# Query projections for two batches at once, and key copies in halves, in a PixArt-like block on one core

## The chip, the core and the metric

The kernel runs on one core of a Trainium2 chip. The metric is the device time of one execution in microseconds (us). The engines are PE (TensorE), DVE (VectorE), ACT (ScalarE) and POOL (GpSimd); SP (SyncE) issues almost all of the DMAs. All five run their own streams of instructions and meet at semaphores.

## The reference

Two transformer layers over 8 batches of 112 tokens, 256 channels, 16 heads of 16 channels, with 375 context tokens per batch. Layer 0 is a cross attention with adaptive norms. Layer 1 is a modulated self attention, a second cross attention and an MLP.

```python
# layer 0
xq, xkv = ada_ln(x, cond, Wss_q), ada_ln(ctx, cond, Wss_kv)
q = xq @ Wq + bq;  k, v = split(xkv @ Wkv + bkv)
x = x + softmax(q k^T / 4) v @ Wp + bp
# layer 1
q, k, v = split(modulate(layer_norm(x)) @ qkv_w + qkv_b)
x = x + gate_msa * (softmax(q k^T / 4) v @ self_o_w + self_o_b)
q = layer_norm(x, g, b) @ q_w + q_b;  k, v = split(ctx @ kv_w + kv_b)
x = x + softmax(q k^T / 4) v @ cross_o_w + cross_o_b
x = x + gate_mlp * (gelu(modulate(layer_norm(x)) @ mlp_w1 + mlp_b1) @ mlp_w2 + mlp_b2)
```

## The kernel before

The work is cut into 24 attentions, here called batches: 0 to 7 are layer 0, 8 to 15 the self attention, 16 to 23 the second cross attention; 24 to 31 are the MLP's. `SEQ` gives the order in which attentions are worked off. Every engine's whole order is written out by hand in a table of tokens (PE_ORDER, DVE_ORDER, ACT_ORDER, POOL_ORDER, SP_ORDER). A token is a letter, a batch and a part, with a PSUM bank behind @; six banks go round for everything but the score units.

The letters on PE, in the order in which a cross batch needs them: T transposes its context (line 518), K projects its keys in two halves of eight heads (K5 and K5.1, line 529), V its values (540), X transposes its normed tokens (549), Q projects its queries (561). A self batch has Z (self keys, also line 561) and W (self values, 572) instead of T, K and V. Then F: first scores (585 for a cross batch, one head per token, 16 tokens; 592 for a self batch, 4 tokens), of which DVE takes the row maxima (963). N transposes the maxima (600). S: scores again, transposed, with the maxima taken off inside the product (620), ACT makes exponentials of them (757), P multiplies with values (640), in four groups per cross batch. 1, 2 and 3 are the tail of a batch (654, 659, 666): transposes and output projection. H, G, M, J, A and B prepare modulations and biases. D and E are the MLP (677, 687).

Products of scores are made exact to fp32 with bf16 parts: a projection is evicted in fp32 (a query or self key job by ACT at 827, into `job_full`; keys by ACT at 795 and DVE at 993), and POOL splits it into three bf16 parts (a job at 1174 to 1180 in four steps, into `job_part`; keys at 1165 and 1167, into `k_parts`). Six DMAs from SP's queue then copy the parts into a stack, in which the six products of parts lie on 96 partitions: `load_keys` (1308) into one of 4 key stacks (`k_stack`), `load_job` (1327) into one of 5 query stacks (`q_stack`) or 3 self key stacks (`k_self_stack`). There are two job buffers, and a job's split waits until the job two earlier has landed. A stack is free when the scores of the batch that last used it are done. SP's other copies in this stretch are context loads (1288, two DMAs each), weights (1252, 1260), biases (1271, 1275) and gates (1336).

POOL also copies five staged weights into an order by head dimension (`stage_ordered`, 1129) and makes the norms (1153 to 1159). Exponentials lie in 8 probability buffers.

## Time and profile before

| | us |
|---|---|
| median of 3 runs | 445.24 |
| lowest and highest run | 442.92, 450.93 |
| profiled execution | 443.11 |
| its span (first to last instruction) | 441.2 |
| PE busy in the span | 409.0 (93%) |
| DVE, ACT, POOL busy | 264.1, 237.3, 225.9 |

The span is a little shorter than the time of the same execution, since the time holds start and end as well. Times within a trace count from the span's start. Busy time holds neither waits nor the issuing of DMAs; PE's is that of pipelined matmuls, so the time that one more of them costs is read from one start to the next. "x8" in a row of PE is a count of records; an fp32 matmul leaves two.

### The profile page before, as it was taken

The page shows a single profiled execution, that of the slowest core. Times are in us where ns is not written, and L with a number is a line of the kernel's source. Part 1 is how long each engine was busy: PE and PEld are TensorE (multiplying, and loading weights), DVE is VectorE, ACT ScalarE, POOL GpSimd, SP SyncE. Part 2 cuts the span into 40 slices and gives each one's busy share as a digit, 9 for nine tenths or more (in the row PEclk, how much of TensorE's full clock was granted, in tenths as well). Part 3 has the DMA queues.
Part 4 walks back from the last instruction along what each step waited for, and adds up shares of the span by engine and source line. Part 5 has one row for each costly group of instructions (what it writes and reads, how often), then busy time and mean ns, then how long its engine had stood idle before and what let it go on. Part 6 is the DMA issues. An engine that isn't in the chain of part 4 may idle for free.

```text
span 441.2 us, 12452 instructions
## 1 busy us (share of the span) xinstructions
PE 409.0 (93%) x4421; PEld 307.1 (70%) x4421; DVE 264.1 (60%) x697; ACT 237.3 (54%) x542; POOL 225.9 (51%) x383
## 2 busy tenths in 40 slices
...
GB/s 229 196 209 250 246 208 133 205 55 131 107 157 133 129 167 92 139 43 72 100 151 148 34 128 57 111 118 85 196 46 3 147 28 2 22 104 57 24 25 24
...
## 3 DMA queue, kind: packets, MB, share of 16 engines
...
q10 hardware_dynamic: 1340, 0.29, 0.3%
...
## 4 chain that ended last, share of the span: by engine, by line
PE 74%; SPq 6%; DVE 6%; DMA 5%; issue 3%; POOL 3%; ACT 1%; ACTq 0%; DVEq 0%; POOLq 0%
PE bank L640 10%; PE bank L620 10%; PE bank L529 8%; PE bank L585 8%; PE bank L540 8%; PE bank L687 6%; PE bank L677 6%; SPq L1327 5%; PE bank L561 5%; PE bank L666 4%; DVE nmax L963 3%; DMA q_stack<-nm_t 2%; PE bank L654 2%; PE bank L518 2%; PE bank L572 2%
## 5 line engine op out<-in xcount | busy, mean ns | idle before, releaser
L963 DVE TENSOR_REDUCE nmax<-bank 112x1 f32<-112x375 f32 x256 | 119.3, 538 | 11.4 <-PE bank L585 11.0
L757 ACT ACTIVATE prob<-bank 125x448 f32<-125x448 f32 (+1 forms) x168 | 86.0, 547 | 28.7 <-PE bank L620 27.1
L585 PE MATMUL bank<-k_stack,q_stack 96*128 96x375 bf16 x256 | 60.6, 322 | 5.0 <-issue 1.8
L620 PE MATMUL bank<-q_stack,k_stack 99*128 99x112 bf16 x768 | 59.8, 213 | 1.9 <-DMA q_stack<-nm_t 1.1
L620 PEld LDWEIGHTS bank<-q_stack,k_stack 99*128 99x128 bf16 x768 | 44.8, 98 | 19.2 <-issue 7.2
L1153 POOL TENSOR_SCALAR x_veps<-x_mv 112x1 f32<-112x1 f32 x32 | 7.4, 231 | 72.4 <-DVE x_mv L956 71.5
L1159 POOL TENSOR_SCALAR x_norm<-x_tokens,x_mv,x_rstd 112x256 f32<-112x256 f32 x32 | 39.5, 1235 | 6.9 <-PE bank L549 3.6
L640 PE MATMUL bank<-prob,v_tokens 125*17 125x112 f32 x1136 | 39.3, 261 | 0.0
L585 PEld LDWEIGHTS bank<-k_stack,q_stack 96*128 96x128 bf16 x256 | 22.7, 97 | 21.2 <-issue 12.4
L1165 POOL CAST k_parts<-k_rest 128x375 bf16<-128x375 f32 x32 | 16.0, 499 | 40.2 <-DVE k_rest L993 40.1
L993 DVE SCALAR_TENSOR_TENSOR k_rest<-bank,bias_channels,k_parts 128x375 f32<-128x375 f32 x32 | 19.2, 604 | 28.0 <-ACT k_parts L795 27.9
L757 ACT ACTIVATE late_space<-bank 125x448 f32<-125x448 f32 (+1 forms) x56 | 28.7, 546 | 11.7 <-PE bank L620 11.6
L795 ACT ACTIVATE k_parts<-bank,bias_channels 128x375 bf16<-128x375 f32 x32 | 18.5, 577 | 27.6 <-PE bank L529 27.5
L827 ACT ACTIVATE job_full<-bank,bias_channels 128x112 f32<-128x112 f32 x64 | 19.1, 352 | 24.0 <-PE bank L561 23.8
L640 PEld LDWEIGHTS bank<-prob,v_tokens 125*17 125x17 f32 x1136 | 24.8, 97 | 9.1 <-issue 3.8
L1174 POOL CAST job_part<-job_full 128x224 bf16<-128x224 f32 x32 | 12.2, 381 | 32.4 <-DMA q_stack<-job_part 14.7
L1167 POOL TENSOR_TENSOR k_parts<-k_rest,k_parts 128x375 bf16<-128x375 f32 x32 | 27.2, 851 | 2.6
L842 ACT ACTIVATE k_stack<-bank,bias_channels 128x224 f32<-128x224 f32 x32 | 14.4, 449 | 23.7 <-PE bank L677 23.7
L1037 DVE TENSOR_TENSOR prob<-bank,k_stack 128x256 f32<-128x256 f32 x7 | 3.0, 425 | 38.9 <-PE bank L687 23.5
L687 PE MATMUL bank<-late_space,k_stack 128*128 128x256 f32 x112 | 25.1, 381 | 1.1 <-ACT k_stack L842 1.0
L677 PE MATMUL bank<-weights,late_space 128*128 128x224 f32 x128 | 25.7, 354 | 0.0
L529 PE MATMUL bank<-ctx_t,weights 128*128 128x375 f32 x64 | 24.4, 519 | 1.2 <-ACT ctx_t L784 0.8
...
## 6 DMA issues: line engine op xcount, KB each, us to landing
k_stack<-k_parts SPq DMA_DIRECT2D x96, 187.5 KB, 4.0
q_stack<-job_part SPq DMA_DIRECT2D x144, 56.0 KB, 2.4
...
k_self_stack<-job_part SPq DMA_DIRECT2D x48, 56.0 KB, 2.0
...
```

Source lines behind the costliest of these rows:

```text
L529: last = pe.matmul(bank[:, 0:L], w[:, c, n * P:(n + 1) * P], sh.ct[CI[i] % 2][:, c, :], start=c == 0, stop=c == CH - 1)
L540: last = pe.matmul(bank[0:KT, (t % 2) * C:(t % 2 + 1) * C], sh.ct[CI[i] % 2][:, c, t * KT:(t + 1) * KT], sh.wkv[i // B][:, c, C:2 * C], st ...
L561: last = pe.matmul(bank[:, m * T:(m + 1) * T], sh.wq[i // B][:, c, at + m * P:at + (m + 1) * P], xt[:, c, :], start=c == 0, stop=c == CH - 1)
L585: last = pe.matmul(bank[:, 0:L], sh.q[0:DEEP, slot, k * T:k * T + P], sh.k_st[CI[i] % N_KST][0:DEEP, k, 0:L], start=True, stop=True)
L620: last = pe.matmul(sh.score_t[n % 2][:, j * T:(j + 1) * T], stored, sh.q[:, POS[i] % N_Q, h * T:(h + 1) * T], start=True, stop=True)
L640: last = pe.matmul(pv[32 * j:32 * j + D + 1, a * T:(a + 1) * T], v, sh.prob[(UNIT0[i] + u) % N_PROB][0:rows, j * T:(j + 1) * T], start=t = ...
L677: last = pe.matmul(bank[:, 0:2 * T], sh.w1[:, c, m * P:(m + 1) * P], sh.xtm[:, c, 2 * p * T:2 * (p + 1) * T], start=c == 0, stop=c == CH - 1)
L687: last = pe.matmul(bank[:, 0:C], sh.hid[:, m, q * P:(q + 1) * P], sh.w2[:, m, :], start=m == 0, stop=m == NH - 1)
L757: act.activation(sh.prob[n % N_PROB][0:rows, :], sh.score_t[n % 2][0:rows, 0:GH * T], ACT.Exp, scale=SCALE).then_inc(sg.exp_done, 1)
L963: dve.tensor_reduce(nmax[:, k:k + 1], bank[0:T, 0:L], AX_X, ALU.max, negate=True).then_inc(free, 1)
L1159: pool.tensor_scalar(sh.xn[j][:, :], sh.x[:, b, :], sh.mv[:, j, 0:1], sh.rstd[:, j:j + 1], ALU.subtract, ALU.mult).then_inc(sg.xn_done, 1)
L1167: pool.tensor_tensor(kp[:, 2, n, :], sh.kr[:, n, :], kp[:, 1, n, :], ALU.subtract).then_inc(sg.split_done, 1)
```

## The change

Batches 2i and 2i+1 form a pair. Their normed tokens go side by side into one buffer, and one job projects 224 columns: 16 jobs of queries and self keys instead of 32. A query stack holds a pair, its two batches interleaved by head (`column`), in 3 slots, a self key stack in 2 slots; there are 2 pair buffers of tokens, and a single job buffer (`N_JOB`), of twice the size. `load_job` still issues six DMAs per job, each of twice the bytes.

The copy of a batch's keys becomes two: `load_keys(i, n)` issues six DMAs for half n (the even heads or the odd ones), as soon as that half is split, and a first score waits for its own half alone. The key stacks stay 4. Probability buffers go from 8 to 6, self values from 3 to 2. The copies of staged weights move from POOL to ACT.

All order tables are new. `SEQ` puts the batches of a pair near each other: 0, 3, 1, 2, 8, 9, 5, 4, 10, 11, 6, 7, 12, 13, 16, 17, 15, 14, 19, 18, 20 to 23.

```diff
-QB = H * T + P - T
+QB = 2 * H * T + P - T
-N_KST, N_V, N_Q, N_SELF, N_PROB, N_XT, N_CTX, N_GATE, N_BANK = 4, 3, 5, 3, 8, 3, 3, 2, 6
-SEQ = [0, 1, 3, 2, 8, 4, 9, 10, 5, 11, 6, 16, 12, 7, 17, 14, 13, 18, 15, 22, 19, 20, 21, 23]
+N_KST, N_V, N_SV, N_PROB, N_CTX, N_GATE, N_BANK, N_Q, N_SELF, N_XT, N_JOB = 4, 3, 2, 6, 3, 2, 6, 3, 2, 2, 1
+SEQ = [0, 3, 1, 2, 8, 9, 5, 4, 10, 11, 6, 7, 12, 13, 16, 17, 15, 14, 19, 18, 20, 21, 22, 23]
...
+def pair(i):
+    return i - i % 2
...
+def column(i, h):
+    return (2 * h + i % 2) * T
...
     def projection(f):
...
-                last = pe.matmul(bank[:, m * T:(m + 1) * T], sh.wq[i // B][:, c, at + m * P:at + (m + 1) * P], xt[:, c, :],
+                last = pe.matmul(bank[:, 2 * m * T:2 * (m + 1) * T], sh.wq[i // B][:, c, at + m * P:at + (m + 1) * P], xt[:, c, :],
...
     def first_scores(f):
...
-            pe.wait_ge(sg.k_in[CI[i] % N_KST], 16 * NTERM * (CI[i] // N_KST + 1))
+            pe.wait_ge(sg.k_in[CI[i] % N_KST][k % CH], 16 * NTERM * (CI[i] // N_KST + 1))
...
+    def stage_ordered(n):
+        act.wait_ge(sg.w_in[STAGED[n]], 16)
...
+            last = act.activation(out, source, ACT.Copy)
...
     def split_job(f):
...
-        wait(pool, sg.job_in[j % 2], 16 * NTERM * (j // 2))
+        wait(pool, sg.job_in[j % N_JOB], 16 * NTERM * (j // N_JOB))
...
-    def load_keys(i):
+    def load_keys(i, n):
...
-        sp.wait_ge(sg.split_done, max(POOL_NO["K", i, n] for n in range(CH)) + 1)
+        sp.wait_ge(sg.split_done, POOL_NO["K", i, n] + 1)
         for t, w in enumerate(TERMS_K):
-            sp.dma_start(sh.k_st[ci % N_KST][t:DEEP:NTERM, :, 0:L], sh.kp[ci % 2][:, w, :, :]).then_inc(sg.k_in[ci % N_KST], 16)
+            sp.dma_start(sh.k_st[ci % N_KST][t:DEEP:NTERM, n::CH, 0:L], sh.kp[ci % 2][:, w, n, :]).then_inc(sg.k_in[ci % N_KST][n], 16)
...
     def load_job(f):
...
+            o = order[at[i] - ring]
+            sp.wait_ge(sg.st_psum, max(UNIT0[x] + units(x) for x in (o, o + 1)))
         sp.wait_ge(sg.job_step, 4 * (job_split_no(f) + 1))
         for t, w in enumerate(terms):
-            sp.dma_start(dest[t:DEEP:NTERM, 0:H * T].rearrange("d (h x) -> d h x", h=HC),
-                         sh.part[j % 2][:, w, :, :]).then_inc(sg.job_in[j % 2], 16)
+            sp.dma_start(dest[t:DEEP:NTERM, at[i] % ring, 0:2 * H * T].rearrange("d (h x) -> d h x", h=HC),
+                         sh.part[j % N_JOB][:, w, :, :]).then_inc(sg.job_in[j % N_JOB], 16)
```

**SP's queue in the head.** Before, from the second query job on: the jobs are Q1, Q3 and Q2, with the keys of batches 1 and then 3 between them (`k_parts` are the split keys, `job_part` a split job, x6 the six DMAs of a group).

```order
L1327 DMA q_stack<-job_part1 16x8x224 x6
L1260 DMA late_space<-in_L1_xcond_ada_w_dram 128x1536
L1327 DMA q_stack<-job_part0 16x8x224 x6
L1308 DMA k_stack<-k_parts1 16x16x375 x6
L1252 DMA wqkv1<-in_L1_xcond_qkv_w_dram 128x2x256
L1252 DMA wo1<-in_L1_xcond_self_o_w_dram 128x2x256
L1327 DMA q_stack<-job_part1 16x8x224 x6
L1288 DMA ctx_tokens1<-in_ctx_1024_dram 112x768
L1288 DMA ctx_tokens1<-in_ctx_1024_dram 13x768
L1308 DMA k_stack<-k_parts0 16x16x375 x6
```

After, from the first pair (Q0 and Q1) on:

```order
L1345 DMA q_stack<-job_part0 16x8x448 x6
L1279 DMA late_space<-in_L1_xcond_ada_w_dram 128x1536
L1329 DMA k_stack<-k_parts1 16x8x375 x6
L1329 DMA k_stack<-k_parts0 16x8x375 x12
L1307 DMA ctx_tokens0<-in_ctx_1024_dram 112x768
L1307 DMA ctx_tokens0<-in_ctx_1024_dram 13x768
L1271 DMA wqkv1<-in_L1_xcond_qkv_w_dram 128x2x256
L1345 DMA q_stack<-job_part0 16x8x448 x6
L1317 DMA k_self_stack<-k_stack 3x3600 x2
```

A group of keys has half the heads (16x8 rows of 375 instead of 16x16), a job rows of 448 instead of 224. Between the first and the second pair of queries now stand three half groups of keys: the second half of batch 3 and both halves of batch 1.

**PE between the first scores of batch 0 and its scores.** Before, from the rest of F0 on (L585 first scores, L540 values, L529 keys, L600 maxima, L620 scores):

```order
L585 MATMUL bank<-k_stack,q_stack 128x375 x12
L540 MATMUL bank<-weights,ctx_t 125x256 x4
L529 MATMUL bank<-ctx_t,weights 128x375 x4
L540 MATMUL bank<-weights,ctx_t 125x256 x2
L600 MATMUL bank<-ident_bf,nparts 48x112
L489 MATMUL bank<-late_space,silu_t 8x256 x4
L485 MATMUL bank<-late_space,silu_t 8x256 x8
L518 MATMUL bank<-ident,ctx_tokens 128x125 x6
L498 MATMUL bank<-ident,late_space 128x128 x2
L620 MATMUL bank<-q_stack,k_stack 128x112 x12
```

After (L603 first scores, L547 keys, L618 maxima, L638 scores):

```order
L603 MATMUL bank<-k_stack,q_stack 128x375 x16
L507 MATMUL bank<-late_space,silu_t 8x256 x4
L503 MATMUL bank<-late_space,silu_t 8x256 x8
L547 MATMUL bank<-ctx_t,weights 128x375 x4
L536 MATMUL bank<-ident,ctx_tokens 128x125 x3
L618 MATMUL bank<-ident_bf,nparts 48x112
L603 MATMUL bank<-k_stack,q_stack 128x375 x11
L638 MATMUL bank<-q_stack,k_stack 128x112 x4
L603 MATMUL bank<-k_stack,q_stack 128x375
L638 MATMUL bank<-q_stack,k_stack 128x112 x4
L603 MATMUL bank<-k_stack,q_stack 128x375 x2
L638 MATMUL bank<-q_stack,k_stack 128x112 x8
```

Keys and values of batch 3 no longer stand between F0 and N0, the keys of batch 2 do, and ahead of the first score unit there are now eleven first scores of other batches: one of batch 1, ten of batch 3.

**SP's queue from K5 to the next jobs.** Before, from the keys of batch 5 on: K5, a weight, Q10, K6, Q5, Z10, K16.

```order
L1308 DMA k_stack<-k_parts1 16x16x375 x6
L1260 DMA late_space<-in_L1_xcond_mlp_w2_dram 128x4x256
L1327 DMA q_stack<-job_part1 16x8x224 x6
L1308 DMA k_stack<-k_parts0 16x16x375 x6
L1327 DMA q_stack<-job_part1 16x8x224 x6
L1327 DMA k_self_stack<-job_part0 16x8x224 x6
L1308 DMA k_stack<-k_parts1 16x16x375 x6
```

After, K5's two half groups are followed by a context and a weight; from there on the rows are both half groups of K4 (x12), Q8, a context, a weight, Z8, both half groups of K6, a context, a weight and Q4.

```order
L1329 DMA k_stack<-k_parts1 16x8x375 x12
L1345 DMA q_stack<-job_part0 16x8x448 x6
L1307 DMA ctx_tokens0<-in_ctx_1024_dram 112x768
L1307 DMA ctx_tokens0<-in_ctx_1024_dram 13x768
L1279 DMA late_space<-in_L1_xcond_mlp_w2_dram 128x4x256
L1345 DMA k_self_stack<-job_part0 16x8x448 x6
L1329 DMA k_stack<-k_parts0 16x8x375 x12
L1307 DMA ctx_tokens1<-in_ctx_1024_dram 112x768
L1307 DMA ctx_tokens1<-in_ctx_1024_dram 13x768
L1279 DMA late_space<-in_L1_xcond_mlp_w2_dram 128x4x256
L1345 DMA q_stack<-job_part0 16x8x448 x6
```

Each batch's keys are two groups, and all jobs go through the one buffer `job_part0`, a Z directly behind its Q but for a context and a weight.

## Rows read from the trace of the kernel before

**Rows 1.** Page: engines' busy time; chain by engine; the score units' group.
```profile
PE 409.0 (93%) x4421; PEld 307.1 (70%) x4421; DVE 264.1 (60%) x697; ACT 237.3 (54%) x542; POOL 225.9 (51%) x383
...
PE 74%; SPq 6%; DVE 6%; DMA 5%; issue 3%; POOL 3%; ACT 1%; ACTq 0%; DVEq 0%; POOLq 0%
...
L620 PE MATMUL bank<-q_stack,k_stack 99*128 99x112 bf16 x768 | 59.8, 213 | 1.9 <-DMA q_stack<-nm_t 1.1
```

**Rows 2.** One stretch of 20 us: its length, busy time of each engine, PE clock, DMA share, GB/s.
```profile
40.00:60.00 20.00, 15.45 (x90) 8.66 (x90) 19.47 (x48) 4.79 (x10) 16.84 (x28) 0.91 0.99 247
```

**Rows 3.** Timeline of SP's queue in the head: start, duration (us), line, copies.
```profile
23.56 4.52 SPq L1308 DMA_DIRECT2D k_stack<-k_parts  x6
...
30.69 0.91 SPq L1288 DMA_DIRECT2D ctx_tokens<-in_ctx_dram  x2
...
33.61 3.79 SPq L1327 DMA_DIRECT2D q_stack<-job_part  x6
...
48.15 3.94 SPq L1308 DMA_DIRECT2D k_stack<-k_parts  x6
...
53.36 3.83 SPq L1327 DMA_DIRECT2D q_stack<-job_part  x6
```

**Rows 4.** Timeline of PE in the head: start, duration, line, operation, idle time before.
```profile
39.96 0.80 PE L585 MATMUL bank<-k_stack,q_stack 96*128 96x375 bf16 x4 [1.85 <-issue]
...
45.56 1.96 PE L540 MATMUL bank<-weights,ctx_t 128*125 128x256 f32 x8
47.36 2.69 PE L529 MATMUL bank<-ctx_t,weights 128*128 128x375 f32 x8
49.89 1.02 PE L540 MATMUL bank<-weights,ctx_t 128*125 128x256 f32 x4
53.28 0.29 PE L600 MATMUL bank<-ident_bf,nparts 112*48 112x112 bf16 x1 [2.37 <-DVE nparts L979]
...
58.75 0.57 PE L620 MATMUL bank<-q_stack,k_stack 99*128 99x112 bf16 x8 [0.79 <-DMA q_stack<-nm_t]
```

**Rows 5.** Timeline of DVE in the head: the maxima of batch 0.
```profile
40.32 7.36 DVE L963 TENSOR_REDUCE nmax<-bank 112x1 f32<-112x375 f32 x16
```

**Rows 6.** Timeline of SP's queue later.
```profile
157.14 4.84 SPq L1327 DMA_DIRECT2D q_stack<-job_part  x6
162.07 4.09 SPq L1327 DMA_DIRECT2D k_self_stack<-job_part  x6
...
186.13 0.58 SPq L1336 DMA_DIRECT2D gate_self<-gate_rows  x1
```

**Rows 7.** Timeline of PE: the first scores of batch 11.
```profile
167.73 0.95 PE L592 MATMUL bank<-k_self_stack,q_stack 96*128 96x112 bf16 x16 [2.14 <-issue]
```

**Rows 8.** Stretches of 2 us behind that wait, columns as in rows 2.
```profile
168.00:170.00 2.00, 1.94 (x19) 1.51 (x17) 1.75 (x4) 0.00 (x0) 1.32 (x2) 0.83 0.67 215
170.00:172.00 2.00, 2.00 (x8) 1.52 (x7) 1.80 (x8) 0.36 (x1) 0.00 (x0) 0.50 0.38 90
172.00:174.00 2.00, 2.00 (x10) 1.42 (x9) 0.21 (x2) 0.37 (x1) 0.80 (x2) 0.81 0.36 85
```

**Rows 9.** Timeline of PE in a dense stretch.
```profile
103.88 0.77 PE L640 MATMUL bank<-prob,v_tokens 125*17 125x112 f32 x24
104.58 0.37 PE L620 MATMUL bank<-q_stack,k_stack 99*128 99x112 bf16 x4
104.79 1.10 PE L561 MATMUL bank<-x_t,wqkv 128*128 128x112 f32 x8
105.73 0.60 PE L654 MATMUL bank<-ident,pv_sb 128*112 128x128 f32 x4
```

**Rows 10.** Chain that ended last, in order of time, in the MLP: start, us, what.
```profile
409.89 6.05 PE bank L677 x32
```

**Rows 11.** Copies by form: count, KB each, median us to landing.
```profile
q_stack<-job_part SPq DMA_DIRECT2D x144, 56.0 KB, 2.4
```

**Rows 12.** POOL by line and shape: a longer step of a split.
```profile
L1176 POOL TENSOR_TENSOR job_rest<-job_full,job_part 128x224 f32<-128x224 f32 x32 | 19.9, 622 | 2.6
```

More of the change, by code:

```diff
@@ L163 @@
[L163 to L166 removed]
+R0 r0 w0 L0 K0 R3 K0.1 L1 R2 L3 R1 K3 Q0 K3.1 L2 K1 o0 K1.1 R5 b0 b1 Q2 b3 b2 R4 w1 K2 K2.1 R6 L8 L5 b5 K5 K5.1 R7 L9
@@ L167 @@
+K4 K4.1 L4 Q8 L11 b4 L7 b7 Z8 K6 K6.1 L10 Q4 L6 b6 K7 K7.1 Q10 b8 b9 w2 Z10 Q6 b10 b11 K16 K16.1 L13 L17 K17 L12 L16
+Q12 b12 b13 Z12 K17.1 L14 Q16 L19 L18 K19 K19.1 L15 Q14 Z14 K18 K18.1 b17 b16 Q18 b15 b18 b19 L21 b21 b14 L24 K20
+K20.1 L25 L20 b20 Q20 L22 b22 K21 K21.1 L23 b23 Q22 K22 K22.1 K23 K23.1 L27 L26 L29 L28 L30 L31 b30 b24 b29 b28 b26
+b25 b27
 """
 SP_ORDER = """
[L170 to L171 removed]
@@ L172 @@
-g11 Q12 Q7 g12 Z12 g14 Q17 c20 c19 K17 K18 c21 Q14 Z14 g13 K22 c23 Q13 Z13 K19 Q18 Q15 g15 Z15 Q22 Q19 K20 Q20 K21 Q21
-K23 Q23 x2 x6 x3 x4 x5 m0 x7 x0 x1 y0 y2 y1 y4 y3 y5 y6
+l0 c0 l2 h0 l3 l19 l1 c3 o1 o2 o3 h3 l4 l20 c1 c2 l5 K0 l10 K0.1 l21 c5 l7 l12 l22 K3 l13 c4 Q0 l14 K3.1 K1 K1.1 c6 l6
+Q2 o4 l8 l9 K2 l11 K2.1 G0 c7 g8 g9 l15 K5 K5.1 c16 l16 K4 K4.1 Q8 c17 l17 Z8 K6 K6.1 c19 l18 Q4 K7 c18 K7.1 Q10 Z10
+g10 g11 Q6 K16 K16.1 c20 K17 g12 g13 Q12 Z12 K17.1 Q16 c21 K19 K19.1 Q14 c22 Z14 K18 g15 K18.1 Q18 g14 c23 K20 K20.1
```

316 lines of the change are left out of this document (154 added, 162 removed).

## Prediction

> **What bounds the kernel now.** I read the page's table of engines and its chain first: PE is busy for 93% of the span and carries 74% of the chain, SP's queue 6% [rows 1]. So PE's work is the floor, and what else counts is where PE stands still. In the table of 20 us stretches PE is full but for the start, the end, 40 to 60 us, where it is busy for 15.45 at a clock of 0.91 [rows 2], and a short stand around 167 us.
>
> In both places SP is the cause. Its queue in the head runs without a gap from 23.56 us to the copy at 53.36 [rows 3], and F0, the first scores of batch 0, starts at 39.96 after 1.85 us of waiting, 2.6 us behind the end of Q0's copy (33.61 plus 3.79) [rows 3, 4]. At 167.73 PE has waited 2.14 us for the first scores of batch 11, whose self keys (the copy at 162.07) stood behind the one at 157.14 [rows 6, 7]. The clock pays a second time: after that wait two microseconds show a granted clock of 0.50, the lower of the two levels, between slices of 0.83 and 0.81, so that about 1.7 us of work go lost [rows 8].
>
> What a copy costs SP is the row to look at twice. Six key copies of 187.5 KB take 3.94 us to issue, six query copies of 56 KB take 3.79 to 3.83 [rows 3]: 3.3 times the bytes, and 3% more time. A gate copy, 112 rows, takes 0.58 alone [rows 6]. SP pays by the DMA, not by the byte.
>
> **The change, part by part.**
>
> *Projections in pairs.* 32 jobs of four matmuls 112 columns wide become 16 jobs of 224. One job now takes PE 0.94 us (104.79 to 105.73) [rows 9]. The MLP's first product has the shape of the new one (128x128 by 224, fp32): x32 in 6.05 us [rows 10], so eight records, one paired job, take 1.51. PE saves 32 x 0.94 - 16 x 1.51 = 30.1 - 24.2 = 5.9 us, on the path as everything on PE is. **-5.9**.
>
> *Copies per DMA.* Pairing takes 16 groups of six DMAs off SP (32 jobs to 16), halving the key copies adds 16 groups. The total stays at 48 groups, but it shifts: the cross batches, which open the kernel, need keys first, and now each needs two groups before its first scores are complete. No row shows a half copy. Bounds for a group of six: 3.8 us, as the query copies (56 KB in 256 rows; a half copy has 94 KB in 128); and 3.0, from two context copies in 0.91 us, some 0.46 each plus a gap [rows 3]. The gate's 0.58 lies nearer the upper end [rows 6]. I take **3.6 for six half copies, 3.8 for six of a pair**, between the single query's 3.8 and the key's 3.94.
>
> The Trainium skill has a rule that speaks for the change: "DMA: Bandwidth & Descriptors", section "Issuing engines are not separate DMA queues", says that the time a sequencer needs to initiate a DMA "is usually small relative to the DMA itself". By it the halves would cost SP next to nothing and the time would be that of the first rival below. The trace disagrees: 3.79 us go into issuing what then lands in a median of 2.4 [rows 3, 11].
>
> *The head.* SP's order after the change, walked with these prices. The first half of K0 can start about 2.7 us earlier than the whole did, at 20.9 (an estimate, one half's matmuls and split not waited for). Single loads take 0.52 (five of them from 28.08, where the first key group ends, to 30.69), a context 0.95 with its gap, the two loads of line 1275 2.0 (31.60 to 33.61) [rows 3]. So: K0.0 4.2 (the first group took 4.52, not 3.9 [rows 3]), a weight 0.5, K0.1 3.8, four biases 2.1, a context 0.95, two weights 1.0, line 1275 2.0, K3.0 3.6, a weight and a context 1.5, the pair Q0 and Q1 3.8: issued by 44.3, and F0 at 46.9 with the 2.6 us of before. Behind it a weight 0.55, then K3.1, K1.0 and K1.1 (10.8), 1.5 for a context and a weight, the pair Q2 and Q3 3.8: issued by 60.95, landed at 63.5. What PE has between is F0, whose maxima pace it at 7.36/16 = 0.46 us each on DVE [rows 5], the A products, K2, N0 and one score of batch 1: N0 is due at about 57, and then **PE waits at F3.0 for the second pair**, some 6 us. In PE's order ten scores of batch 3 stand ahead of S0, on four banks, so that DVE's 0.46 paces them: S0 at 63.5 + 3.4 = 66.9, against 58.75 [rows 4]. Ahead of S0 PE will have done more than before: 11 scores more (1.8) and both halves of K2 (2.53, [rows 4], 47.36 to 49.89), less a context transpose, a token transpose and one product (0.9), 3.4 in all. Head: 66.9 - 58.75 - 3.4 = **+4.7**. The 2.37 us that PE waited ahead of N0 [rows 4] go into this: whatever N0 gains from the staging copies leaving POOL, F3.0 waits for SP.
>
> *The stall at F11 goes*, with its slow clock, as batch 11's keys come with batch 10's: 2.14 + 1.7 = **-3.8** [rows 7, 8].
>
> *The new waits behind S0.* From K5 to Q4 the SP queue holds six half groups (21.6), three pair groups (11.4), three contexts and three weights (4.8). It starts 4.5 us behind PE's K5 (an estimate: one half's matmuls 1.3, its eviction and split 3.2). There is one job buffer: Z8's split can't start until Q8 has landed (2.4), and a paired split takes about 3.4 on POOL (four steps, of 0.62 for the longer ones at 224 elements [rows 12], bounds 2.0 and 4.0), less what SP does meanwhile (1.6): about 4 us in which SP waits. With the landing: 21.6 + 11.4 + 4.8 + 4.5 + 4.0 + 2.3 = 48.6 us. PE's work from K5 to F5 is eight key halves (1.27 each, 10.1), three values (1.80 + 0.9, 8.1) [rows 4], four jobs (6.0), and some 50 pieces like those of rows 9 (score units of 0.21, value groups of 0.70, transposes, tails), 17: 41.3, with the small waits between them about 43.4. **5.2 late**, in part at F8, the rest at F5. From F5 to F10: K7's halves 7.2, a context 1.0, Q10 3.8, landing and split 5.7, Z10 3.8, landing 2.3, from 2.3 ahead of F5: 21.5, against 18.8 of PE's (32 scores at DVE's 0.46, and the rest). **2.7 late.** The same walk at the other places: Q6 0.7, Z12 0.2, Z14 1.9, and K21's second half 0.7, whose cover is ten microseconds against a chain of evict, split, issue and landing. Together **+11.3**, and the two waits of over 2 us (F5, F10) bring the slow clock of rows 8 twice, **+3.4**. Walked the same way, the old order loses 1.1 us behind S0, so the method does not make waits by itself.
>
> *Answered alike, at nothing:* six instead of eight probability buffers (all idle time ahead of PE's score units is 1.9 us now, most of it for the maxima's copy [rows 1], so buffers are not what they wait for); staging copies on ACT, as they lie in the head, where PE waits for SP; maxima rows written with a stride, the same bytes in one DMA.
>
> **Sum**, on the profiled execution's 443.1 us (441.2 of span and 1.9 around it, 2.1 below the median of the runs): 443.1 - 5.9 + 4.7 - 3.8 + 11.3 + 3.4 = 452.8, that is **453**. With halves at 3.8: head 5.7, waits 13.6: 456. With 3.0: head 1.7, waits 5.1, one slow clock: 442.
>
> **Rivals.**
>
> *Half copies issue in half the time* (1.9 for six, 0.32 each). Then F0 waits for PE alone, S0 comes near 61 (head -1.1), and only Z14's wait of 1.6 is left: 443.1 - 5.9 - 1.1 - 3.8 + 1.6 = **434**. For it: the new orders then have almost no wait in them. Against: bytes fall by 3.3 from keys to queries, and issue time by 3% [rows 3].
>
> *SP is not behind when the burst comes.* The head's longer stand gives its queue time to drain; if it takes up K5's half as soon as that is split, the waits at F8 and F5 (5.2) and one slow clock go: 452.8 - 6.9 = **446**. For it: POOL and ACT, which feed it, have room there. Against: the 48.6 are mostly issue time, not waiting.
>
> *The other side, clearly slower: landing counts twice.* With one job buffer, each Z copy waits for its Q copy's landing, the split, its own issue and its own landing. A pair's copy carries twice the bytes of a copy that lands in 2.4 [rows 11]; if it lands 0.8 later, and the halves too, the waits at F8, F10, F12 and F15 grow by as much each way, and the walk gives 21.8 instead of 13.6 with groups of 3.8: 456 + 8 = **464**, with 3.6 **461**. It decides from about 0.5 us of later landing.
>
> **How the numbers follow.** The forecast with its price bounds (447 to 458) has 0.55; SP in time, or halves at about 3.0 (441 to 447), 0.22; the cheap halves (433 to 441) 0.13; the late landing (458 to 464) 0.10. The range leaves out the ends of the last two: 437 to 462. A measurement tells about 2% from no change: below 436.3 faster, above 454.1 slower. Faster: most of the third case, 0.12. The forecast case lies on both sides of 454.1, somewhat more of it below; with the second case and the rest, the same 0.48, slower 0.40.
>
> **What would show it.** In the changed kernel's profile: six half copies in 3.4 to 3.8 us on SP; PE idle for about 6 us ahead of the first score of batch 3 and S0 near 67; no wait at F11; waits for the query copies at F5 and F10, each followed by a slice at 0.50; the paired projection at 1.5 us per job. I am wrong if a half group issues in under 3 us, if SP stands idle ahead of F5, or if PE turns out to wait for POOL's splits rather than for SP.

## The result, and the profile after

The changed kernel took 469.23 us (median of three runs, 467.98 to 472.95), the kernel before 445.24 (442.92 to 450.93): a ratio of 1.0585, interval 1.0432 to 1.0738. It is slower, by more than twice what was forecast, and outside the range. The profiled execution took 467.98, with a span of 465.8.

The page answers to [rows 1]: engines, and the chain by engine.

```profile
PE 419.4 (90%) x4293; PEld 308.1 (66%) x4293; DVE 263.6 (57%) x697; ACT 236.4 (51%) x520; POOL 208.1 (45%) x309
...
PE 65%; SPq 12%; DMA 8%; DVE 5%; issue 4%; POOL 3%; ACT 1%; ACTq 0%; DVEq 0%; POOLq 0%
```

PE is busy for 10.4 us more although it has less to do, and stands 14 us more. In the chain the shares of SP's queue (6% to 12%) and of DMA (5% to 8%) took what PE lost.

SP's queue in the head, to set beside [rows 3] (L1329 is the copy of half a key, L1345 that of a pair):

```profile
20.23 3.90 SPq L1329 DMA_DIRECT2D k_stack<-k_parts  x6
...
34.36 3.86 SPq L1329 DMA_DIRECT2D k_stack<-k_parts  x6
...
40.66 3.84 SPq L1345 DMA_DIRECT2D q_stack<-job_part  x6
44.55 0.59 SPq L1279 DMA_DIRECT2D late_space<-in_L_xcond_ada_w_dram  x1
45.18 12.89 SPq L1329 DMA_DIRECT2D k_stack<-k_parts  x18
...
59.66 3.77 SPq L1345 DMA_DIRECT2D q_stack<-job_part  x6
```

Six half copies take as long to issue as six of a pair, 3.8 to 3.9. The two pairs are issued by 44.50 and 63.43; the walk had 44.3 and 60.95.

PE in the head, to set beside [rows 4] (L579 projection of a pair, L603 first scores, L638 scores):

```profile
43.93 3.35 PE L579 MATMUL bank<-x_t,weights 128*128 128x224 f32 x8 [2.26 <-ACT x_t L844]
53.49 5.76 PE L603 MATMUL bank<-k_stack,q_stack 96*128 96x375 bf16 x16 [6.20 <-issue]
...
71.59 3.97 PE L603 MATMUL bank<-k_stack,q_stack 96*128 96x375 bf16 x10 [4.55 <-DMA q_stack<-job_part]
75.35 0.58 PE L638 MATMUL bank<-q_stack,k_stack 99*128 99x112 bf16 x4
```

F0 (the first scores of batch 0) starts at 53.49, 9.0 us behind the end of its copies' issue. The row names no releaser, but the last of the six copies landed 9.5 us after its own issue began at 43.9, just ahead of F0. S0 (the first score unit of batch 0) starts at 75.35 instead of 58.75: 16.6 us of the 24.9 that the profiled execution lost are gone by then. Two pieces of the chain, in order of time, show late landings: a DMA of query weights landed 8.88 us and the last copy of the pair Q2 8.71 us after its issue began. ACT's staging copies waited for the first, and through ACT PE did (the 2.26 us at 43.93); F0 then waited longer for its own copies. F3.0, the first score of batch 3, waited for the second.

```profile
32.41 8.88 DMA k_self_stack<-in_L_xcond_q_w_dram
...
62.83 8.71 DMA q_stack<-job_part
```

The stretches of 20 us that answer to [rows 2] have a DMA share of 1.10 and 0.66, and PE's clock at 0.68 and 0.67. The share alone does not tell the two kernels apart: before it was 0.99 from 40 to 60 us, and there the last copies of the groups issued from 33 to 57 us landed 2.5 to 4.1 us after their issue had ended.

```profile
40.00:60.00 20.00, 11.34 (x36) 5.55 (x36) 8.75 (x23) 3.90 (x9) 11.24 (x18) 0.68 1.10 226
60.00:80.00 20.00, 15.45 (x94) 7.72 (x90) 11.55 (x29) 4.31 (x8) 1.35 (x2) 0.67 0.66 144
```

Later, where [rows 6, 7] had the stall of F11, SP's queue and PE (L610 first scores of a self attention):

```profile
134.26 3.81 SPq L1345 DMA_DIRECT2D q_stack<-job_part  x6
...
143.32 3.77 SPq L1345 DMA_DIRECT2D k_self_stack<-job_part  x6
147.19 8.45 SPq L1329 DMA_DIRECT2D k_stack<-k_parts  x12
...
157.32 3.90 SPq L1345 DMA_DIRECT2D q_stack<-job_part  x6
```

```profile
145.33 1.50 PE L547 MATMUL bank<-ctx_t,weights 128*128 128x375 f32 x4 [1.72 <-ACT ctx_t L811]
149.06 2.76 PE L610 MATMUL bank<-k_self_stack,q_stack 96*128 96x112 bf16 x32 [2.23 <-DMA k_self_stack<-job_part]
165.11 2.38 PE L603 MATMUL bank<-k_stack,q_stack 96*128 96x375 bf16 x7 [4.37 <-DMA q_stack<-job_part]
```

F8 waits 2.23 for its self keys and F5 4.37 for its queries; F11 does not wait. The self keys' copy starts at 143.32, after SP has stood 3.6 us for their split, which had to wait for Q8's landing; from there to F5's queries SP has no gap. F8's keys then landed 1.7 us after their issue, F5's queries 3.8: a context and a weight stand directly ahead of them, and the DMA share is above 1. Stretches of 2 us at and behind these two waits, as in [rows 8]:

```profile
150.00:152.00 2.00, 2.00 (x20) 1.65 (x19) 2.00 (x5) 0.00 (x0) 1.86 (x3) 0.50 0.62 159
152.00:154.00 2.00, 2.00 (x5) 1.18 (x5) 1.90 (x7) 0.78 (x2) 1.81 (x4) 0.50 0.32 81
154.00:156.00 2.00, 2.00 (x5) 0.81 (x5) 0.62 (x3) 0.57 (x1) 1.29 (x2) 0.50 0.59 153
...
160.00:162.00 2.00, 0.74 (x7) 0.42 (x5) 0.42 (x1) 1.01 (x2) 0.25 (x1) 1.00 1.10 287
162.00:164.00 2.00, 0.00 (x0) 0.00 (x0) 0.00 (x0) 0.00 (x0) 0.00 (x0) 0.82 1.04 224
...
166.00:168.00 2.00, 2.00 (x13) 1.33 (x12) 2.00 (x6) 0.10 (x1) 1.86 (x3) 0.50 0.92 229
168.00:170.00 2.00, 2.00 (x25) 1.13 (x22) 1.83 (x5) 1.42 (x3) 1.92 (x3) 0.50 0.85 195
```

Where before one whole slice stood at the lower level (1.2 GHz), here three follow F8's wait and two F5's. Ahead of F8's three PE had also stood 1.72 us for a context, at 145.33. From S0 to the MLP's first product the two kernels read, before and after:

```profile
58.75:383.30 324.55, 317.32 (x3926) 234.68 (x3927) 215.82 (x559) 199.00 (x457) 166.82 (x280) 0.99 0.46 104
```

```profile
75.35:408.90 333.55, 317.61 (x3825) 232.57 (x3824) 217.16 (x562) 192.64 (x426) 153.24 (x216) 0.97 0.36 94
```

9.0 us longer: PE's idle time grows from 7.2 to 15.9, and its busy time stays the same, though the forecast took 9.3 us of work out of it; the mean clock falls from 0.99 to 0.97. In slices of 2 us, busy time multiplied by what the clock lacks of 1.00 comes to 1.7 us before and 10.4 after: 3.0 behind F3.0's wait, 3.3 behind F8's, 2.5 behind F5's, 1.6 at 272 us. Behind this stretch little moves (57.9 us to the span's end before, 56.9 after).

### The profile page after: what moved, and what is told of

The parts are those of the page before. It is cut to its first block, busy times and chain, and to the rows that moved or that the text cites. A ratio compares the mean times of both kernels' runs of the same rounds, so it can differ in the third digit from the quotient of the medians.

```text
span 465.8 us, 12060 instructions
## 1 busy us (share of the span) xinstructions
PE 419.4 (90%) x4293; PEld 308.1 (66%) x4293; DVE 263.6 (57%) x697; ACT 236.4 (51%) x520; POOL 208.1 (45%) x309
## 4 chain that ended last, share of the span: by engine, by line
PE 65%; SPq 12%; DMA 8%; DVE 5%; issue 4%; POOL 3%; ACT 1%; ACTq 0%; DVEq 0%; POOLq 0%
PE bank L603 9%; PE bank L659 9%; PE bank L638 9%; PE bank L547 6%; SPq L1345 6%; PE bank L558 5%; PE bank L706 5%; PE bank L696 5%; SPq L1329 5%; DMA q_stack<-job_part 4%; PE bank L685 4%; PE bank L579 4%; DVE nmax L992 2%; PE bank L673 2%; DMA k_self_stack<-in_L_xcond_q_w_dram 2%
## 5 line engine op out<-in xcount | busy, mean ns | idle before, releaser
L992 DVE TENSOR_REDUCE nmax<-bank 112x1 f32<-112x375 f32 x256 | 121.6, 539 | 36.3 <-PE bank L603 35.5
L776 ACT ACTIVATE prob<-bank 125x448 f32<-125x448 f32 (+1 forms) x150 | 77.3, 544 | 48.4 <-PE bank L638 44.6
L603 PE MATMUL bank<-k_stack,q_stack 96*128 96x375 bf16 x256 | 67.1, 353 | 19.5 <-DMA q_stack<-job_part 9.3
L638 PE MATMUL bank<-q_stack,k_stack 99*128 99x112 bf16 x768 | 61.5, 216 | 0.4 <-ACT prob L776 0.3
L638 PEld LDWEIGHTS bank<-q_stack,k_stack 99*128 99x128 bf16 x768 | 47.0, 99 | 17.6 <-issue 6.7
L1186 POOL CAST k_parts<-k_rest 128x375 bf16<-128x375 f32 x32 | 15.9, 497 | 78.7 <-DVE k_rest L1022 78.7
L603 PEld LDWEIGHTS bank<-k_stack,q_stack 96*128 96x128 bf16 x256 | 24.1, 102 | 40.5 <-issue 24.0
L776 ACT ACTIVATE late_space<-bank 125x448 f32<-125x448 f32 (+1 forms) x74 | 38.5, 545 | 17.3 <-PE bank L638 16.6
L659 PE MATMUL bank<-prob,v_tokens 125*17 125x112 f32 x1024 | 37.2, 264 | 0.5 <-ACT late_space L776 0.4
L547 PE MATMUL bank<-ctx_t,weights 128*128 128x375 f32 x64 | 27.9, 571 | 3.6 <-ACT ctx_t L811 3.6
L1195 POOL CAST job_part<-job_full 128x448 bf16<-128x448 f32 x16 | 9.2, 572 | 47.8 <-DMA q_stack<-job_part 24.4
L659 PEld LDWEIGHTS bank<-prob,v_tokens 125*17 125x17 f32 x1024 | 22.7, 98 | 9.9 <-issue 5.8
L854 ACT ACTIVATE job_full<-bank,bias_channels 128x224 f32<-128x224 f32 x32 | 12.6, 445 | 31.4 <-PE bank L579 24.1
```

What stands on the lines that cost most here:

```text
L547: last = pe.matmul(bank[:, 0:L], w[:, c, n * P:(n + 1) * P], sh.ct[CI[i] % 2][:, c, :], start=c == 0, stop=c == CH - 1)
L603: last = pe.matmul(bank[:, 0:L], sh.q[0:DEEP, slot, o:o + P], sh.k_st[CI[i] % N_KST][0:DEEP, k, 0:L], start=True, stop=True)
L638: last = pe.matmul(sh.score_t[n % 2][:, j * T:(j + 1) * T], stored, sh.q[:, Q_AT[pair(i)] % N_Q, column(i, h):column(i, h) + T], start=Tru ...
L659: last = pe.matmul(pv[32 * j:32 * j + D + 1, a * T:(a + 1) * T], v, sh.prob[(UNIT0[i] + u) % N_PROB][0:rows, j * T:(j + 1) * T], start=t = ...
L776: act.activation(sh.prob[n % N_PROB][0:rows, :], sh.score_t[n % 2][0:rows, 0:GH * T], ACT.Exp, scale=SCALE).then_inc(sg.exp_done, 1)
L992: dve.tensor_reduce(nmax[:, k:k + 1], bank[0:T, 0:L], AX_X, ALU.max, negate=True).then_inc(free, 1)
```

## The experiments

Three theories. **A**: SP's issue time, 0.6 us per DMA whatever its bytes, sets the new waits, in the head too. **B**: in the head it is the DMA engines that are full; a copy lands once what was issued ahead of it has moved, and the new order puts more bytes ahead of F0 and S0. **C**: the low clock is a cost of its own, since a wait of some microseconds is paid a second time behind it. Starts such as S0 are read from one execution each. Two kernels with the same order in the head, head2 and head2_q, have S0 at 72.66 and 69.70, so a difference of up to 3 us between two of them proves nothing by itself.

*In the head: bytes or issue time?*

**keys_whole**: whole keys again, in the new order.

```
-            sp.dma_start(... k_st[...][t:DEEP:NTERM, n::CH, 0:L], kp[ci % 2][:, w, n, :])
+        if n == 0:
+            return
...
+            sp.dma_start(... k_st[...][t:DEEP:NTERM, :, 0:L], kp[ci % 2][:, w, :, :])
```

> The changed kernel with each batch's keys copied whole again: six DMAs of 187.5 KB when the second half is split, instead of twice six of 93.8 KB. Same bytes, 96 DMAs (16 groups, some 61 us) less on SP. Theory A (SP's queue: what counts is 0.6 us of issue per DMA): the waits behind S0 that a late query copy ends (2.2 us at the first scores of batch 8, 4.4 at those of batch 5) go, with the slow clock behind them; F0 comes from 53.5 to 46 to 47 us, since one group and the half group of batch 3 no longer stand ahead of the first pair: 448 to 453 us. Theory B (in the head the 16 DMA engines are full and a copy lands when the bytes issued ahead of it have moved): F0 gains only the 560 KB of batch 3's half, some 2.5 us; the second pair has the same bytes ahead, so S0 stays near 75: 455 to 462 us.

481.4 us, 1.0864 (1.0800 to 1.0927) of before. Sixteen groups fewer to issue, and 12 us slower than the changed kernel. F0 came 5.3 us earlier (48.21), but S0 only 1.1 (74.24): the first score of batch 1 now waits for the end of its whole key, and batch 3's for their pair, whose last copy landed at 70.4.

```profile
64.14 0.47 PE L603 MATMUL bank<-k_stack,q_stack 96*128 96x375 bf16 x1 [4.26 <-DMA q_stack<-job_part]
70.47 3.97 PE L603 MATMUL bank<-k_stack,q_stack 96*128 96x375 bf16 x10 [5.86 <-DMA q_stack<-job_part]
```

The wait that the first row puts down to a query copy is for K1, which landed then. A as the single cause falls: the new order needs the halves. B's time (455 to 462) was missed as well, and F0 lies nearer to A's 46 to 47 than to B's 51. The rest of the 12 us was lost behind S0 (D0, the MLP's first product, at 422.0 instead of 408.9), where PE stood 23.6 us instead of 15.9; why is open.

**loads_behind**: bulk loads put behind the pair that they stood ahead of.

```
-K3 l13 c4 Q0 l14 K3.1 K1 K1.1 c6 l6 Q2 o4
+K3 Q0 l13 c4 l14 K3.1 K1 K1.1 Q2 c6 l6 o4
```

> The changed kernel with the first half of the modulation weights (768 KB) and one context load (375 KB) issued behind the first pair of queries instead of ahead of it, and another context (375 KB) and a weight (256 KB) behind the second pair. Nothing else changes. Theory A (issue time): three or four DMAs of some 0.6 us less ahead of each pair: F0 2.3 us earlier, the first score of batch 3 some 3.5 earlier, 464 to 466 us. Theory B (bytes ahead, at the 0.25 MB per us that the head moves): F0 4.5 us earlier (49), the first score of batch 3 at 66 or as early as the maxima of batch 0 let it, 458 to 463 us.

465.1 us, 1.0494 (1.0428 to 1.0560). F0 starts at 49.05, as B said (A: 51.2): the pair Q0 was issued only 0.3 us earlier, but its last copy landed 4.0 us after its issue instead of 8.9. The whole time lies in A's range (464 to 466) and not in B's (458 to 463). Part of the gain then goes into the wait for the context that was put behind; DVE, which normalizes it, holds F0's maxima up:

```profile
49.05 1.46 PE L603 MATMUL bank<-k_stack,q_stack 96*128 96x375 bf16 x4
54.28 5.01 PE L603 MATMUL bank<-k_stack,q_stack 96*128 96x375 bf16 x12 [3.77 <-DVE bias_rows L1029]
```

**extra_load**: one useless load of 768 KB ahead of the pair Q0, the converse.

```
-K3 l13 c4 Q0
+K3 l13 c4 l23 Q0     (l23: 768 KB of contexts into the key stack that the fourth key waits for)
```

> The changed kernel with one more DMA in SP's queue just ahead of the first pair of queries: 768 KB of context, of no use, into a key stack that is not yet in use. Theory A (SP's issue time bounds the head): one DMA more, 0.6 to 1.3 us; F0 at 54 to 55, S0 at 76. Theory B (the DMA engines are full there, and a copy lands when the bytes ahead of it have moved): at 0.25 MB per us the first pair lands 3 us later, F0 at 56.5, and the second too, as nothing empties the queue between: first score of batch 3 at 74.5, S0 at 78 to 78.5, the whole 470 to 472 us.

470.3 us, 1.0584 (1.0515 to 1.0654), in time no different from the changed kernel. F0 came 5.1 us later, where B had 3 and A 1; S0 at 78.4, as B said (A: 76), which is 3.0 later and by itself no more than two executions can differ. What stands out is that the bytes held SP up too: the pair's six DMAs, 3.84 us in the changed kernel, took 9.12 to issue.

```profile
42.16 0.62 SPq L1299 DMA_DIRECT2D k_stack<-in_ctx_dram  x1
42.83 9.12 SPq L1352 DMA_DIRECT2D q_stack<-job_part  x6
```

**head_order**: the first half of the modulation weights (l13) behind the pair Q0, the pair Q2 ahead of their second half (l14), of half a key and of a context.

```
-K3 l13 c4 Q0 l14 K3.1 K1 K1.1 c6 l6 Q2 o4
+K3 c4 Q0 l13 K3.1 K1 Q2 l14 K1.1 c6 l6 o4
```

> The changed kernel with another order of SP's queue in the head alone: the first half of the modulation weights (768 KB) behind the first pair of queries, and the second pair ahead of the second half of them, of batch 1's second key half, of a context and of a weight. The context that DVE needs ahead of F0's maxima stays where it was. Theory B (a copy lands when the bytes issued ahead have moved): the first pair lands some 3 us earlier (F0 at 50), the second is issued 5 to 7 us earlier with 1.9 MB less ahead of it and lands before the maxima of batch 0 are transposed, so that the wait of 4.6 us ahead of the first score of batch 3 goes: S0 at 67 to 69 instead of 75.4, and 458 to 462 us. Theory A (issue time alone): F0 1.2 us earlier, the second pair 5 to 7 us earlier: S0 at 69 to 70, 461 to 464 us. If neither bounds the head (another wait, on DVE or ACT, takes over): within 2 us of the changed kernel.

469.9 us, 1.0603 (1.0546 to 1.0660). The pair Q2 landed at 64.7, 7 us earlier, and the wait moved to what it had passed: the products with the modulation weights, which stand ahead of F3 in PE's order, wait 11 us. S0 came at 80.1, 4.7 later, where both theories had it 5 to 8 earlier.

```profile
68.72 1.45 PE L507 MATMUL bank<-late_space,silu_t 128*8 128x256 f32 x6 [11.21 <-DMA late_space<-in_L_xcond_ada_w_dram]
```

**head2**: these products behind F1.1, and both halves of their weights and half a key of batch 1 behind the pair Q2.

```
-K3 l13 c4 Q0 l14 K3.1 K1 K1.1 c6 l6 Q2 o4        PE: F0.15 A1 A0 K2 ... F3.15 F1.1
+K3 c4 Q0 K3.1 K1 Q2 l13 K1.1 l14 c6 l6 o4        PE: F0.15 K2 ... F3.15 F1.1 A1 A0
```

> The changed kernel with the two modulation products that need the 1.5 MB of modulation weights moved on PE (and their reading on DVE) from ahead of the maxima of batch 0 to behind the first score units, and in SP's queue the second pair ahead of both halves of those weights and of batch 1's second key half. No instruction is added or taken away. Theory B: the 2 MB no longer stand ahead of the two pairs; F0 at 50 to 51, the second pair lands near 61, where the maxima of batch 0 are just done, S0 at 66 to 68 instead of 75.4, and the whole at 459 to 462 us. Theory A (issue time): F0 at 52, the second pair 5 to 6 us earlier (66), S0 at 70, 463 to 465 us. If neither: 467 us or more.

468.8 us, 1.0570 (1.0510 to 1.0629). F0 at 50.55, no wait at F3; the copies of the pair Q2 land in a median of 2.3 us where the changed kernel's took 5.3 (copies issued from 54 to 59 us here, from 59 to 64 there):

```profile
q_stack<-job_part SPq DMA_DIRECT2D x6, 112.0 KB, 2.3
```

```profile
q_stack<-job_part SPq DMA_DIRECT2D x6, 112.0 KB, 5.3
```

But S0 needs one more DMA, the 10.5 KB of maxima, issued by ACT at 64.14, behind the bulk loads that now stood just ahead, and landed 7.6 us after that was done:

```profile
64.14 0.89 ACTq L892 DMA_DIRECT2D q_stack<-nm_t  x1
```

```profile
72.66 0.56 PE L638 MATMUL bank<-q_stack,k_stack 99*128 99x112 bf16 x4 [5.20 <-DMA q_stack<-nm_t]
```

So S0 comes 2.7 us earlier and not the 7 to 9 that B gave when it counted the query copies alone. The Trainium skill's page "DMA: Bandwidth & Descriptors", section "Issuing engines are not separate DMA queues", says that DMAs of the scalar, sync and gpsimd engines end up on the same 16 DMA engines and interleave; this trace agrees: ACT's small copy landed 7.6 us after its issue, while SP's bulk loads were on their way. The time stayed that of the changed kernel, as S0 to the MLP took 337.0 us instead of 333.6.

**light_ada**: the bytes taken away instead of moved. A sixth of the modulation weights is loaded and used for all of their parts, so that the output is another.

```
-        sp.dma_start(to[:, n * k:(n + 1) * k, :], ...)
+        m = C if name == "wada" else to.shape[2]
+        sp.dma_start(to[:, n * k:(n + 1) * k, 0:m], ...)
...
-                    last = pe.matmul(..., sh.wada[:, kk, ADA_PART[m]:ADA_PART[m] + C],
+                    last = pe.matmul(..., sh.wada[:, kk, 0:C],
```

> The changed kernel with only a sixth of the two halves of the modulation weights loaded (131 KB each in place of 786 KB) and the same columns used by all of the products that read them; the output's modulation is thereby another. The number of SP's DMAs, their order and every instruction of PE stay. Theory B (in the head a copy lands when the bytes issued ahead of it have moved): the reverse of the useless load, which cost 5.1 us at F0 and 3.0 at S0. 655 KB fewer ahead of the pair Q0 bring F0 from 53.5 to 49-50; 1.3 MB fewer ahead of the pair Q2 bring its landing from 71.5 to where SP's issue and a landing of 2.5 set it, 66-67, S0 at 70-71, and the time from 469 to 464-465.5. Theory A (SP's issue alone): the queue issues as before, F0 53.5, S0 75.3, 469 within 1.

465.1 us, 1.0475 (1.0428 to 1.0521). F3 and S0 came where B put them (66-67, 70-71), F0 a little later (49-50):

```profile
50.61 5.77 PE L603 MATMUL bank<-k_stack,q_stack 96*128 96x375 bf16 x16 [3.50 <-issue]
...
66.43 3.97 PE L603 MATMUL bank<-k_stack,q_stack 96*128 96x375 bf16 x10 [3.18 <-DMA q_stack<-job_part]
70.20 0.58 PE L638 MATMUL bank<-q_stack,k_stack 99*128 99x112 bf16 x4
```

SP issued the same DMAs in the same order and, at the pair Q0, 1.2 us later than in the changed kernel; S0 is 5.15 us earlier, and the MLP starts 4.6 earlier. The last copy of the pair Q2 landed 1.8 us after its issue, where the changed kernel's took 8.1, and its slowest execution (466.3) is faster than the fastest of the changed kernel (468.0). So bytes ahead make the landings in the head late; that SP's issue time counts there too, pool_keys shows below.

*Issue time, and other queues.*

**before_halves**: the old kernel and order, each key copied as twelve DMAs of half the heads. The bytes stay.

```
-            sp.dma_start(k_st[...][t:DEEP:NTERM, :, 0:L], kp[ci % 2][:, w, :, :])
+            for n in range(CH):
+                sp.dma_start(k_st[...][t:DEEP:NTERM, n::CH, 0:L], kp[ci % 2][:, w, n, :])
```

> The kernel before, in its old order, with every key copy issued as two sets of six DMAs of half the heads, one directly behind the other; the first scores wait for both as before. Bytes the same, 96 DMAs more on SP. Theory A: each batch's keys cost SP 7.6 us instead of 3.9; S0 (58.75 now) comes 4 to 8 us later, and the stretch from 135 to 171 us, where SP has no gap, is late by another 8 to 11: 455 to 463 us. Theory B, or a half group that issues in half the time: within 3 us of the kernel before.

472.3 us, 1.0673 (1.0571 to 1.0776). A DMA of half the bytes takes 0.69 us in the head, where a whole one took 0.75 [rows 3], and the effect is larger than A's sum: S0 4.2 later, the first scores of batch 11 wait 5.02 (2.14 before), the MLP starts 26 later.

```profile
23.61 8.29 SPq L1309 DMA_DIRECT2D k_stack<-k_parts  x12
```

```profile
181.46 1.65 PE L592 MATMUL bank<-k_self_stack,q_stack 96*128 96x112 bf16 x16 [5.02 <-issue]
```

With bytes unchanged, the number of DMAs alone makes this kernel slower, as A says, though A's sum ended at 463. From S0 to the MLP PE stands 22.8 us instead of 7.2, most of it ahead of first scores, and is busy for 6.5 more, at a mean clock of 0.97 instead of 0.99.

**q_between**: the pairs Q8 and Q10 between the two halves of a key copy.

```
-K4 K4.1 Q8 c17 l17 Z8 ... K7 c18 K7.1 Q10 Z10
+K4 Q8 K4.1 c17 l17 Z8 ... K7 c18 Q10 K7.1 Z10
```

> The changed kernel with two swaps in SP's queue: Q8 between the halves of K4 instead of behind both, Q10 between those of K7. The single job buffer's chain (landing of Q, split of Z, some 5 us in which SP stands) then runs while SP issues the other half. If that chain and SP's issue time set the waits at the first scores of batches 8 and 5 (2.2 and 4.4 us), the first goes and the second falls below 1, with the slow clock behind them: 459 to 463 us. If the copies' landing or PE's pace set them: 467 to 469 us.

466.4 us, 1.0491 (1.0437 to 1.0545). F5 waits 3.2 us less, F8 2.4 more, where it should have waited no longer; F5's queries again landed 3.8 us after their issue, behind the same context and weight. The MLP starts 5.1 earlier:

```profile
149.66 3.15 PE L610 MATMUL bank<-k_self_stack,q_stack 96*128 96x112 bf16 x32 [4.61 <-DMA k_self_stack<-job_part]
...
162.07 1.38 PE L603 MATMUL bank<-k_stack,q_stack 96*128 96x375 bf16 x7 [1.16 <-DMA q_stack<-job_part]
```

**before_order**: old kernel, bias loads behind Q0, and Q11 with its self keys ahead of K16.

```
-c4 l22 Q0 l13            Z10 K16 c18 Q11 Z11 c22
+c4 Q0 l22 l13            Z10 Q11 Z11 K16 c18 c22
```

> The kernel before with two moves in SP's queue: the bias loads of 2.0 us behind Q0's copy instead of ahead of it, and the copies for batch 11 ahead of K16's and of a context. If SP's issue time bounds the old order in these two places: F0 up to 1.8 us earlier, and most of the 2.1 us wait at batch 11's first scores goes, with 1.7 us of slow clock: 439 to 442 us against 443.8. If the landing in the full DMA engines bounds F0 and a copy of K16 is then late: 443 to 446 us.

450.2 us, 1.0160 (1.0118 to 1.0202): a miss. With the two bias loads out of its way, Q0's issue began 1.2 us earlier and took 1.2 longer; F0 came later, at 41.96. Behind it F11 gained and F6 lost 5.32 us of waiting for its queries, which had to stand behind.

```profile
32.42 4.99 SPq L1327 DMA_DIRECT2D q_stack<-job_part  x6
```

**pool_keys** and **before_pool_keys**: key copies issued from POOL's queue, after its split; the second halves in the changed kernel, all of them in the old one.

```
     def split_keys(f):
+        pool.wait_ge(sg.split_done, ...)
+        for t, w in enumerate(TERMS_K): pool.dma_start(k_st[...], kp[...]).then_inc(sg.k_in[...], 16)
```

> The changed kernel with the second half of each batch's keys copied from POOL's queue, directly behind the split that POOL does itself, instead of from SP's: SP has 16 groups (61 us) less, POOL 16 more. Bytes and copies are the same. Theory A: behind S0 SP's queue is never late; the waits at batches 8 and 5 (2.2 and 4.4 us) go, the head is shorter by some 5 us as the second pair is issued two groups earlier: 455 to 459 us. Theory B: the waits behind S0 shrink, but in the head the bytes are the same and S0 stays at 74 to 76: 459 to 464 us. If POOL pays more per DMA than SP, its splits come late: over 469 us.

> The kernel before with the key copies (16 groups of six whole ones, 62 us) issued from POOL's queue behind POOL's split instead of from SP's. Theory A: SP has room in both places where PE stood: the 2.1 us wait at batch 11's first scores goes, with 1.7 us of slow clock, and S0 comes 1 to 3 us earlier: 437 to 441 us against 443.8. Theory B: the wait at batch 11 goes, the head stays: 439 to 442 us. If POOL pays more per DMA, or its splits come late behind the issues: 444 us or more.

483.0 us (1.0871, interval 1.0798 to 1.0944) and 486.4 (1.0949, 1.0878 to 1.1019). In the first, F8 waits 0.1 us for copies and F5 not at all: with SP relieved both waits are gone, as A says (though PE now stands 3.0 inside F8 for DVE's maxima). S0 comes 4.9 earlier, as A said, with the bytes unchanged, where B kept it at 74 to 76. But six DMAs take POOL 3.41 us, so that its normalized tokens are late, and PE waits for these 19.5 us in all (22.2 in the second):

```profile
23.19 3.41 POOL L1198 DMA_DIRECT2D k_stack<-k_parts  x6 [0.67 <-POOL k_parts L1188]
```

```profile
PE bank L567 <- POOL x_norm L1180: 19.5, 9, 3.7
```

*The clock.*

**filler** and **filler2**: products of the identity ahead of F0, F3, F8 and F5, so that PE does not stand there; 40, 30, 14 and 28, then 22, 18, 9 and 18.

```
+        for _ in range({("F",0,0): 40, ("F",3,0): 30, ("F",8,0): 14, ("F",5,0): 28}.get(f, 0)):
+            pe.matmul(bank[:, 0:64], sh.ident[:, :], sh.ident[:, 0:64], start=True, stop=True)
```

> The changed kernel with products of the identity on PE, of no use to the result, ahead of four tokens that wait: 40 ahead of F0, 30 ahead of the first score of batch 3, 14 ahead of batch 8's and 28 ahead of batch 5's. They fill most of the time in which PE stands. Theory C (a good part of what the waits cost is the lower clock granted behind them, 0.50 for 6 to 12 us after each of the three long ones): with PE busy the clock stays up, S0 comes at most 1 us earlier as the copies end its wait, but the 8 us behind the first score of batch 3, and the 7 behind each of the waits at batches 8 and 5, lose nothing: 458 to 462 us. If the clock is no separate cost: 467 to 469 us, or more where the products run over the wait.

> The changed kernel with identity products on PE of no use to the result ahead of the same four tokens as in the first run with such products, but fewer, as those took 0.22 us each and ran over the waits: 22, 18, 9 and 18. Theory C (the lower clock behind a wait is a cost of its own): S0 no later than 76, and from S0 to the first product of the MLP, 333.5 us in the changed kernel, at least 6 us less: 460 to 463 us. If DVE's and SP's pace bound the stretches behind the waits: 466 to 469 us.

470.2 us in the profiled run (a second took 478.7) and 471.3 (1.0621, 1.0554 to 1.0689): neither gained time. The first set ran longer than the waits, and S0 came 6.5 late; from S0 to the MLP it then took 329.2, 4.4 less than the changed kernel, with its useless products in it:

```profile
81.90:411.10 329.20, 319.33 (x3909) 237.14 (x3908) 214.99 (x562) 192.49 (x426) 152.98 (x216) 0.99 0.36 96
```

The shorter set gave no time back (334.6 us, F5 still waited 2.2). But the clock stayed up where PE did not stand, behind F8 and F5 in the first and behind F8 in the second, and fell in the second behind F5. Without the useless products (9.65 and 6.31 us there) PE is busy for 309.7 and 313.9 us, 7.9 and 3.7 less than in the changed kernel. So the low clock's cost is real, as C says; only, the useless products take the place of what they save.

**head2_q**: head2 and q_between together.

> The changed kernel with both orders that gained something in one: the head with the modulation weights behind the pair Q2 and their products behind F1.1 (S0 2.7 earlier alone), and the pairs Q8 and Q10 put between the two halves of a key copy (5.1 earlier at the MLP alone). The gains lie in different places: if they add, S0 at 72.7, D0 at about 402-403, the time 462-464. If the low clock's cost is what sets the stretch (theory C), the second gives nothing beside the first, 467-469. Theory B says it can't come near the kernel before (444), as the bytes ahead of S0 are the same.

462.4 us, 1.0403 (1.0349 to 1.0456): the best order of the changed kernel that was tried, 6.8 under it, S0 at 69.7 and the MLP at 403.9. From S0 to the MLP it takes 334.2 us, head2 alone 337.0 and the changed kernel 333.6, so the pairs between the halves give their gain beside a shorter head too, though 2.8 here and 5.8 by themselves. The forecast time was met, but not by its split: S0 came 3 us earlier than in head2 with the same head. It stays 18 us above the kernel before: none of the orders tried undid either part of the loss.

## Why the prediction was wrong

*Right.* The price by the DMA: halves issue in 3.8 to 3.9, which is the upper bound (3.8; 3.6 was taken; by the prediction's own sum it gives 456). The places: idle ahead of F3.0, F8 and F5, none at F11. SP's stand of some 4 us for Z8's split: 3.6. The waits behind S0: F8 and F5 were forecast 5.2 late and waited 6.6 together; PE's idle time there grew by 8.7 us, where +11.3 and the 2.14 of F11 made 9.2. F10's 2.7 did not come, and small waits elsewhere made up for it. Only the size of the pairs was a little off: 1.60 us from one job's start to the next instruction's (1.51 forecast, 0.94 each before [rows 9]), 16 times, so 4.5 us saved and not 5.9:

```profile
122.95 1.68 PE L579 MATMUL bank<-x_t,wqkv 128*128 128x224 f32 x8
124.55 0.39 PE L659 MATMUL bank<-prob,v_tokens 125*17 125x112 f32 x8
```

*The step that failed* is the landing in the walk of the head: "issued by 44.3, and F0 at 46.9 with the 2.6 us of before", and the same for the pair Q2, "issued by 60.95, landed at 63.5". The issue at 44.3 was right within 0.2 us; the landing took 9.0. At the pair Q2 the landing took 8.1, 5.6 more than assumed, and the issue was 2.5 late, as three half groups took 12.89 us instead of 10.8, partly the upper price and partly an issue that was held up (light_ada, with fewer bytes outstanding, issues them in 11.80). S0 came at 75.35 and not 66.9: **8.45 us** of the 15.2 between forecast and measurement lie here. [rows 2] held a warning, a DMA share of 0.99 in the very stretch, which the walk did not use. A landing of 2.6, read where the engines had just kept up, does not hold when an order puts whole keys, pairs with twice the bytes and the same bulk loads ahead of S0. light_ada (bytes away, S0 5.15 earlier), head2 (bytes behind, the pair's copies in 2.3 instead of 5.3) and extra_load (bytes added, F0 5.1 later) show it from both sides.

The rival "landing counts twice" named late landing, but put it behind S0. There five of the first six groups of pairs (Q8 to Q6) landed 1.6 to 1.7 us after their issue, and it did not decide. The exception is Q4, for which F5 waits: 3.8, where 2.3 was counted. These 1.5 us are about what F8 and F5 waited more than forecast (1.4), so the same step failed there too, in small.

Two smaller slips. The copies of staged weights on ACT were put at nothing; they held PE 2.26 us, and it cost nothing only because F0 waited longer for its own copies. And where the prediction sets the issue of six DMAs (3.79) against the landing of one (2.4), it compares unlike things: the issue of one takes 0.63.

*The second miss* is the slow clock: +3.4 for two waits, less 1.7 for F11's, 1.7 each as in [rows 8]. None was counted behind F3.0's wait, and no reason given. Busy time from S0 to the MLP should have fallen by 7.6 (9.3 of work out, 1.7 of clock in) and rose by 0.3, **7.9 us**. The clock took 8.7 more than before (10.4 against 1.7) where 1.7 was forecast, which is 7.0 of it, 3.0 of them behind F3.0; the pairs' lesser gain is 1.4; the two overshoot by 0.5. The idle time (0.5 less than forecast), the MLP (1.0 less) and what lies around the span (0.3 more) make up the rest of the 15.2.

What is open: how the two causes share the head, since both fewer bytes (light_ada) and a shorter queue (pool_keys) bring S0 some 5 us earlier; why the sixth copy of a group lags, which is 3 to 4 us of each late landing, and which B's simple form does not explain (K3.1's first copy, issued after the pair Q0's sixth, landed 0.6 us before it); and why the mixed kernels (whole keys in the new order, halves in the old) lose 12 and 28 us, more than their groups cost in the walk.
